# Sixteen strided exponentials with a scale operand in place of one product and one wide exponential

## The diff under test

The product on VectorE and the wide exponential on ScalarE go. In their place ScalarE runs sixteen exponentials, one for each state. Each reads the 128 values of `dcols` (Delta), takes that state's column of `adl` (A) as a scale operand, one value for each partition, and writes 128 elements of `ab`, 16 elements apart. `abuf` is still written later in the chunk, by the product with C.

```diff
             for ci in range(NC):
                 v3 = [128, TT, 16]
-                p.tt(abuf.rearrange("p (t n) -> p t n", n=16),
-                     dcols[:, :, None].broadcast_to(v3),
-                     adl[:, sl(ci, 16)][:, None, :].broadcast_to(v3))
-                p.act(ab[:], abuf[:], AF.Exp)
+                for n in range(16):
+                    p.act(bass.AP(tensor=ab, offset=n,
+                                  ap=[[2048, 128], [16, TT]]),
+                          dcols[:], AF.Exp,
+                          scale=adl[:, ci * 16 + n:ci * 16 + n + 1])
                 p.stt(bw.rearrange("p (t n) -> p t n", n=16),
                       ab.rearrange("p (t n) -> p t n", n=16), -1.0,
                       iadl[:, sl(ci, 16)][:, None, :].broadcast_to(v3),
```

## The computation

```python
Bm = sequence @ W_B.T + b_B                      # [b, s, 16]
Cm = sequence @ W_C.T + b_C
Delta = softplus(sequence @ W_Delta.T + b_Delta + bias_Delta)   # [b, s, 1]
A_bar = exp(A[None, None] * Delta[..., None])    # [b, s, 1024, 16]
B_bar = 1.0 / A * (A_bar - 1.0) * Bm[..., None, :]
def step(state, xs):
    Ab, Bb, x, c = xs
    state = state * Ab + x[..., None] * Bb
    y = einsum('bdn,bn->bd', state, c)
    return (state, y)
```

## The kernel as it stood

| | us |
|---|---|
| time, median of 2 runs (lowest, highest) | 11177.6 (11116.42, 11238.78) |
| the profiled execution, its own time | 11122.02 |
| its span on the slowest core | 11120.3 |
| state-space block, from about | 2240 to 6200 |
| VectorE busy in that stretch | 2844.55 of 3960 |
| ScalarE busy in that stretch | 385.74 of 3960 |
| TensorE busy in that stretch | 367.49 of 3960 |

### Profiler output for the unedited kernel

The page is one execution under the profiler, slowest core; times in us unless marked ns, Lnnn a source line. Parts: engine busy times, 40 slices in busy tenths (PEclk is TensorE's granted clock), DMA queues, the critical chain, the costliest instruction groups (busy, mean ns, idle before and its releaser), DMA issues.

```text
span 11120.3 us, 73824 instructions; the slowest of 8 cores (11074.5 to 11120.3 us)
## 1 busy us (share of the span) xinstructions
PE 6138.6 (55%) x23140; PEld 2420.2 (22%) x23140; DVE 4833.6 (43%) x6422; ACT 1972.0 (18%) x3084; POOL 39.5 (0%) x45
## 2 busy tenths in 40 slices
PE   2899999911000000110000299999984467777774
PEld 2444444300000000000000244444431211111111
DVE  3110111166777777667777511111112245555553
ACT  1211111111000000110001221211111232223221
POOL 0000000000000000000000000000000000000000
PEclk6999999855555555555555599999975555555556
DMA  2021113000000000000000112113201000000000
GB/s 62 16 46 31 31 31 61 1 0 0 0 0 0 0 0 0 0 0 0 0 0 0 31 24 38 31 31 53 39 18 37 1 3 0 0 0 1 0 10 30
DMA packets 76137, 175.38 MB, mean 16 GB/s; under 512 B 15800, under 2 KB 18616, under 8 KB 75342
## 3 DMA queue, kind: packets, MB, share of 16 engines
q0 software_dynamic: 55056, 139.30, 7.5%
q1 hardware_dynamic: 20702, 31.37, 0.9%
HBM read 298.68 MB, written 11.27 MB: 28 GB/s over the span
## 4 chain that ended last, share of the span: by engine, by line
PE 48%; DVE 34%; ACT 6%; issue 5%; DMA 5%; DVEq 1%; another core or an unknown queue 0%; ACTq 0%; SPq 0%; POOLq 0%
PE moe_pmo L221 15%; PE moe_pm L221 14%; DVE mb_sh L263 9%; PE at_psc L221 5%; DVE mb_bw L229 5%; DVE mb_abuf L229 5%; DMA moe_w<-L_ffn_W 4%; PE at_pmav L221 3%; DVE mb_bw L246 3%; DVE mb_ybt L259 3%; PE mb_pm L221 2%; ACT mb_ab L253 2%; DVE x_sb L229 2%; DVE at_rrs L275 2%; PE at_pm L221 2%
## 5 line engine op out<-in xcount | busy, mean ns | idle before, releaser
L225 PE MATMUL mb_pmy<-ident_f,mb_ybt 128*128 128x128 f32 x128 | 57.2, 447 | 3333.2 <-DVE mb_ybt L259 3333.2
L221 PE MATMUL moe_pm<-moe_zT,moe_w 128*128 128x512 bf16 x8192 | 1799.5, 382 | 6.4 <-DMA moe_w<-L_ffn_W 6.4
L221 PE MATMUL moe_pmo<-moe_w,moe_h 128*128 128x512 bf16 x8192 | 1793.2, 381 | 8.5 <-DMA moe_w<-L_ffn_W 8.3
L246 DVE SCALAR_TENSOR_TENSOR x_sb<-moe_pmo,moe_cw,x_sb 128x512 f32<-128x512 f32 x512 | 384.5, 751 | 3202.6 <-PE moe_pmo L221 3156.3
L253 ACT ACTIVATE moe_h<-moe_pm,moe_b1c 128x512 bf16<-128x512 f32 x1024 | 703.5, 687 | 2453.4 <-PE moe_pm L221 2452.1
L263 DVE TENSOR_TENSOR_SCAN mb_sh<-mb_ab,mb_state,mb_bw 128x128 f32<-128x128 f32 x2048 | 993.9, 485 | 219.3 <-DVE mb_sh L263 6.9
L221 PEld LDWEIGHTS moe_pm<-moe_zT,moe_w 128*128 128x128 bf16 x8192 | 805.4, 98 | 985.6 <-issue 64.5
L221 PEld LDWEIGHTS moe_pmo<-moe_w,moe_h 128*128 128x128 bf16 x8192 | 804.0, 98 | 989.2 <-issue 59.2
L225 PEld LDWEIGHTS mb_pmy<-ident_f,mb_ybt 128*128 128x128 f32 x128 | 23.3, 182 | 3387.5 <-issue 3387.5
L253 ACT ACTIVATE mb_ab<-mb_abuf 128x2048 f32<-128x2048 f32 x128 | 244.2, 1908 | 2782.0 <-DVE mb_abuf L229 2782.0
L240 DVE TENSOR_SCALAR at_scb<-at_psc 128x512 f32<-128x512 f32 x640 | 442.0, 691 | 538.4 <-PE at_psc L221 528.3
(11 more groups left out here) (167 smaller groups left out, 4181.2 us busy)
## 6 DMA issues: line engine op xcount, KB each, us to landing
moe_w<-L_ffn_W POOLq DMA_DIRECT2D x32, 4096.0 KB, 27.5
x_sb<-x_in SPq DMA_DIRECT2D x1, 8192.0 KB
out<-x_sb SPq DMA_DIRECT2D x1, 8192.0 KB
lp_wsb<-L_ffn_W SPq DMA_DIRECT2D x1, 4096.0 KB
lf_wet<-wet_scr SPq DMA_DIRECT2D x2, 2048.0 KB
wet_scr<-lp_wet SPq DMA_DIRECT2D x1, 2048.0 KB
at_wo<-L_attn_W_O POOLq DMA_DIRECT2D x1, 2048.0 KB, 13.8
lf_hbs<-hb_scr SPq DMA_DIRECT2D x2, 512.0 KB
```

The costliest lines, as they stand in the source:

```text
L221: lambda e: e.matmul(out, lhsT, rhs, start=start, stop=stop),
L225: self.emit("tensor", lambda e: e.transpose(out, in_, ident), reads=[in_, ident], writes=[out])
L246: self.emit(eng, lambda e: e.scalar_tensor_tensor(out=out, in0=in0, scalar=scalar, in1=in1, op0=op0, op1=op1), reads=rd, writes=[out])
```

## A guess before measuring

VectorE was taken to set the pace, with `bw` starting 8.1 us after the last scan, not 10.16. Saving 235 us and losing 96 gave about 140 net of 11120: 11000 us predicted, between 10830 and 11110.

## On the chip

The edit cost 0.82% of the run time.

The changed kernel is slower, a little: the ratio of its time to that of the kernel before is 1.0082, 95% interval [1.0049, 1.0115]. The median is 11312.13 us against 11281.48 over all runs, the lowest 11174.36 against 11091.33, that is 83 us more. The profiled execution spans 11207.0 us, against 11120.3.

The account below looks back on a forecast made before the run.

Parts of the forecast that it names:

- the length of one exponential: In each chunk's ScalarE chain: 128 elements take about 0.31 us, from 203 ns for one element and 1.90 us for 2048.
- the pointer operand: On each small exponential: operations with a pointer operand take 294 ns where others take 203, so 0.09 us more.
- the gap behind the operation ahead: Between ScalarE's small exponentials: the gap behind an operation of the same engine is 1.5/16 = 0.09 us.
- the sum: For the sixteen exponentials of a chunk: 16 x (0.31 + 0.09 + 0.09), about 7.9 us.
- the strongest way to the other side: Writes 16 elements apart double an element's time: 0.11 us per exponential, 1.7 us per chunk, 220 us, about 11230 us.
- The ledger by place: Later chunks save 2.1 us each, 112 x 2.1 = 235 us; first chunks of tiles lose 16 x 6.0 = 96 us.
- The waits between the exponentials: In each chunk, every write of `ab` overlaps the one before, so the sixteen wait for each other, about 7.9 us.

## Review

### Why the prediction was wrong

The kernel became slower, by a ratio of 1.0082, because the sixteen small exponentials of a chunk, each waiting for the one before, take 9.56 us. They begin after the last scan of the preceding chunk. From the end of that scan to the next pass of VectorE that reads their result (`bw`) the old product and wide exponential took 10.16 us, the sixteen take 9.76. So in seven chunks of eight almost nothing was gained (0.40 us each, 45 us in all), while in the first chunk of each tile, where the product had been hidden behind the copies of B and C, 9.88 us replaced 2.01 (126 us lost).

- **The step that failed is the length of one exponential.** The prediction put 128 elements at 0.31 us, the pointer operand at 0.09 and the gap behind the operation ahead at 0.09, 0.49 us each and 7.9 for sixteen. Measured: an operation of 508 ns and a pace of 0.60 us, so the gap of 0.09 was right and the operation was not. The missing 0.11 us is the write with a stride, which the sum put at nothing: with the same exponentials writing neighbouring elements, all waits kept, one took 401 ns, the sixteen 7.81 us, and the kernel ran at 0.9886 of the time before, [0.9815, 0.9958]: some 127 us faster (47 to 206), near the 140 that were forecast. In the sum, 16 x 0.107 = 1.7 us in each of 128 chunks, 219 us: the distance from 140 us faster to 80 us slower.
- **That term was named, and left out of the range.** The prediction gave, as the strongest way to the other side, about 11230 us if writes 16 elements apart doubled the time of an element, and yet ended its range at 11110. (Its own terms add up to 11120 - 140 + 220 = 11200; the profiled execution spans 11207.0.) No row of the kernel before had a ScalarE write with each element apart from the next, and the estimate took the length of a contiguous one for it, with no reason given. A range that took this in would have reached up to that time.
- **The operand was priced rightly.** With a constant as scale one exponential fell from 508 to 417 ns: 91, where the trace of the kernel before gave 294 - 203 = 91 for a bias. The Trainium skill (ScalarE: Activation LUTs, What ACT_TABLE_LOAD costs) says that each such pointer operand adds about 93 ns; the runs agree.
- **The ledger by place was right in kind.** The forecast had a gain of 235 us in the later chunks and a loss of 96 in the first ones; it came to 45 and 126. With the old form put back in the first chunk of each tile alone the kernel took 11051.31 us at its lowest, ratio 0.9959 [0.9938, 0.9979], faster than the kernel before.
- **The waits between the exponentials were the larger price.** The forecast counted the 0.09 us gap behind each, not the overlap that a wait forbids. With these waits left out (they protect nothing, since the exponentials write different elements) one began every 0.29 us instead of every 0.60; the sixteen took 4.89 us, shorter than VectorE's 5.8 us beside them, and the kernel fell to 10666.63 us, ratio 0.9666 [0.9513, 0.9819]. So either cause undone alone turns the loss into a gain: the stride accounts for the miss of the forecast, and the waits cost more. From the changed kernel's span of 11207.0 us, neighbouring writes took away 204 us, leaving out the waits 542.

Left open: whether the 0.107 us of a strided write grows with the number of elements or is a fixed price, for only 128 elements were run; what neighbouring writes without waits would take; and whether the sixteen of a first chunk, issued ahead of the copies of B and C, would be hidden there.

### What to carry to other kernels

When one wide operation is split into many small ones, count each at its own length, with its operands and its access pattern, and ask for every access pattern whether a row of the trace has it; if none has, put the price of that into the range. Then see whether the small ones wait for each other: a tracker that goes by the stretch of memory between the first and the last element makes interleaved strided writes into a chain, and that can cost more than the operations. Last, look at each place where the old form was hidden, here the first chunk of a tile: where it stands in the program now, the split form only loses there (9.88 us in place of 2.01).

### What was not expected of the hardware

Writing 128 fp32 elements 64 bytes apart instead of side by side made a ScalarE exponential 107 ns longer (508 against 401). The Trainium skill (SBUF — State Buffer, Door 1: The DMA port swizzle) says that the memory has lines of 16 bytes and that each access that crosses to a new line pays a penalty. The measured direction agrees; the page gives no time for it, and no run here shows that the lines are the cause.

Back-to-back exponentials that don't wait overlap by 0.19 us of their 0.48, strided as they are. In the kernel before, a wide one that waited for no earlier ScalarE operation began at 4493.93, 0.11 us ahead of the end of its predecessor, a copy out of PSUM:

```profile
4493.44 0.60 ACT L253 ACTIVATE mb_cmb<-mb_pm 128x512 f32<-128x512 f32 x1 [2.28 <-PE mb_pm L221]
```

The Trainium skill (ScalarE: Activation LUTs, What ACT_TABLE_LOAD costs) puts the overlap of back-to-back operations at about 93 ns; for these it was twice that, and the measurement decides.
